# Recommendation tower on one core: layers 2, 0 and 1 of three tiles taken as blocks in one turn, the same chunks split

### Which function is being tuned?

```python
e = jnp.stack([tbl_f[ids[:, f]] for f in range(39)], axis=1)     # 1024 x 39 x 16, f32
x0 = xk = e
for idx, (W, b) in enumerate(((w0, b0), (w1, b1), (w2, b2))):    # W: 39 x fk x 128, fk = 39, 64, 64
    z = relu(einsum('bhd,bkd,hks->bsd', x0, xk, W) + b[None, :, None])
    if idx != 2:
        xk = z[:, :64, :]; direct.append(z[:, 64:, :])
    else:
        direct.append(z)
z = concatenate(direct, axis=1).sum(-1)                          # 1024 x 256
h = concatenate([z, dense_ctx], axis=1)                          # 1024 x 272
y = relu(relu(h @ W_top1 + b_top1) @ W_top2 + b_top2) @ W_top3   # 512, 256, 1
```

### What does the change do?

A turn t now takes layer 2 of tile t, layer 0 of tile t+3 and layer 1 of tile t+2, each as a block, one after another, on VectorE and on TensorE. Each layer keeps its units, and the same chunks are split. High and low parts have three places that belong to fixed units, the stacked half chunk of layer 1 has another PSUM bank, and 2a is formed in one instruction. The turns at the two ends leave out the tiles that do not exist.

```diff
-FORMED = (["0a", "0b", "1a", "1b", "1c", "1d", "1e"],
-          ["0a", "0b", "2b", "2a", "2c", "2d", "1a", "1b", "2e", "1c", "1d", "1e"],
-          ["2b", "2a", "2d", "2c", "2e"])
-HIGHS = (["0a", "1b", "1c", "1d", "1s"],
-         ["0a", "2b", "2d", "1b", "2s", "1c", "1d", "1s"],
-         ["2b", "2d", "2s"])
-OWN_LOWS = (["0a", "1c", "1s"],
-            ["0a", "2s", "1c", "1s"],
-            ["2s"])
-POOL_LOWS = (["1b", "1d"],
-             ["2b", "2d", "1b", "1d"],
-             ["2b", "2d"])
-TAKEN = (["0a", "0b", "1a", "1b", "1c", "1e", "1d", "1s"],
-         ["0b", "0a", "2a", "2c", "2b", "1a", "2d", "2e", "2s", "1b", "1c", "1e", "1d", "1s"],
-         ["2a", "2c", "2b", "2d", "2e", "2s"])
+AHEAD = (3, 2, 0)
+FIRST = -AHEAD[0]
+WHOLE = TILES - AHEAD[0]
+FORMED = ["2b", "2c", "2d", "2e", "2a", "0a", "0b", "1b", "1e", "1d", "1c", "1a"]
+HIGHS = ["2b", "2d", "2s", "0a", "1b", "1s", "1d", "1c"]
+OWN_LOWS = ["2s", "0a", "1s", "1c"]
+POOL_LOWS = ["2b", "2d", "1b", "1d"]
+TAKEN = ["2c", "2b", "2a", "2s", "2d", "2e", "0b", "0a", "1s", "1e", "1b", "1d", "1a", "1c"]
 RING = 4
-POOL_RING = 2
-def count(steps, t, unit=None, kinds=range(4), ago=0):
-    start, turn, end = steps
-    def of_kinds(units):
-        return sum(UNITS[u][0] in kinds for u in units)
+PARTS = {"0a": 0, "1c": 0, "2b": 1, "1b": 1, "2d": 2, "1d": 2}
+PLACES = 3
...
-        own_hi = sb("own_hi", [P, UNIT, TILE], F32R)
-        own_lo = sb("own_lo", [P, UNIT, TILE], F32R)
-        pool_hi = sb("pool_hi", [P, POOL_RING, UNIT, TILE], F32R)
-        pool_lo = sb("pool_lo", [P, POOL_RING, UNIT, TILE], F32R)
+        parts_hi = sb("parts_hi", [P, PLACES, UNIT, TILE], F32R)
+        parts_lo = sb("parts_lo", [P, PLACES, UNIT, TILE], F32R)
...
-        stacked_ps = ps[0:HALF, 7, :]
+        stacked_ps = {"1s": ps[0:HALF, 3, :], "2s": ps[0:HALF, 7, :]}
...
+            def turn(t, half, look_up=2):
                 low_parts(t, "2b")
-                gather(t + 3, 1 - half, EARLY, MIDWAY)
                 low_parts(t, "2d")
-                low_parts(t, "1b")
-                gather(t + 3, 1 - half, MIDWAY, SLOTS)
-                rows_free(t + 4, half)
-                low_parts(t, "1d")
-                gather(t + 4, half, 0, EARLY)
-            with pool.Fori(0, TILES - 5, 2) as t:
+                if look_up > 0:
+                    gather(t + 4, half, EARLY, SLOTS)
+                if there(t + 2):
+                    low_parts(t, "1b")
+                    low_parts(t, "1d")
+                if look_up > 1:
+                    rows_free(t + 5, 1 - half)
+                    gather(t + 5, 1 - half, 0, EARLY)
...
+            def turn(t, half, more=True):
+                for letter in "qrp":
                     reload_spread(t, letter, half)
-                if write:
-                    write_x0(t + 3, 1 - half, more)
-            with sp.Fori(0, TILES - 7, 2) as t:
-                reload(t, 0)
-                reload(t + 1, 1)
-            reload(TILES - 6, 0)
-            reload(TILES - 5, 1, more=False)
-            reload(TILES - 4, 0, more=False)
-            reload(TILES - 3, 1, write=False)
+                if there(t + 4):
+                    write_x0(t + 4, half, more)
+                    reload_rotations(t, half)
...
+            def products(t, unit, left, right):
+                before = units_of(FORMED, t - 1)
+                place = len(before) + units_of(FORMED, t).index(unit) - RING
                 if place >= 0:
-                    holder = units[place]
-                    ago = int(t is not START and place < len(FORMED[1]))
+                    holder = (before + units_of(FORMED, t))[place]
+                    ago = int(place < len(before))
                     if UNITS[holder][0] == NATIVE:
-                        dve.wait_ge(used[NATIVE], count(TAKEN, t, holder, [NATIVE], ago))
+                        dve.wait_ge(native_used, count(TAKEN, t, holder, of_kind(NATIVE), ago))
                     elif UNITS[holder][0] == OWN:
                         dve.wait_ge(own_lo_ready, count(OWN_LOWS, t, holder, ago=ago))
                     else:
                         dve.wait_ge(pool_lo_ready, count(POOL_LOWS, t, holder, ago=ago))
                     if holder[1] == "e":
                         dve.wait_ge(own_lo_ready, count(OWN_LOWS, t, holder[0] + "s", ago=ago))
...
+            def form2(t, half):
+                dve.wait_ge(x2_ready, 2 * (t + 1))
+                form(t, half, "2b", x2)
+                dve.wait_ge(x2_swapped, 4 * (t + 1))
+                for unit in ("2c", "2d", "2e", "2a"):
+                    form(t, half, unit, x2)
...
+            def turn(t, half):
+                two, zero, one = there(t), there(t + 3), there(t + 2)
+                if two:
+                    form2(t, half)
+                if zero:
+                    layer0(t, "0a")
+                if two:
+                    stacked_low_parts(t, "2s")
+                if zero:
+                    layer0(t, "0b")
+                if zero:
+                    low_parts(t, "0a")
+                if one:
+                    dve.wait_ge(x1_ready, 2 * (t + 3))
+                    form(t, half, "1b", x1)
+                    dve.wait_ge(x1_swapped, 4 * (t + 3))
+                    form(t, half, "1e", x1)
+                    form(t, half, "1d", x1)
+                    stacked_low_parts(t, "1s")
+                sum01(t)
+                if one:
+                    form(t, half, "1c", x1)
+                if two:
+                    sum2(t)
+                if one:
+                    form(t, half, "1a", x1)
+                    low_parts(t, "1c")
+            for unit in ("0a", "0b"):
+                layer0(-3, unit)
+            low_parts(-3, "0a")
             dve.wait_ge(x1_ready, 2)
-            for unit in ("1a", "1b", "1c", "1d"):
-                if unit == "1c":
-                    dve.wait_ge(x1_swapped, 4)
-                form(START, 0, 0, unit, x1)
-            low_parts(START, "1c")
-            form(START, 0, 0, "1e", x1)
-            dve.wait_ge(pool_lo_ready, 1)
-            def turn(t, half):
-                layer0(t, t + 1)
-                dve.wait_ge(x2_ready, 2 * (t + 1))
-                form_first(t, t, half)
-                dve.wait_ge(x2_swapped, 4 * (t + 1))
-                form(t, t, half, "2c", x2)
-                form(t, t, half, "2d", x2)
-                sum01(t)
-                dve.wait_ge(x1_ready, 2 * (t + 2))
-                form(t, t + 1, 1 - half, "1a", x1)
-                form(t, t + 1, 1 - half, "1b", x1)
-                form(t, t, half, "2e", x2)
-                dve.wait_ge(x1_swapped, 4 * (t + 2))
-                form(t, t + 1, 1 - half, "1c", x1)
-                stacked_low_parts(t, "2s")
-                form(t, t + 1, 1 - half, "1d", x1)
-                low_parts(t, "1c")
-                form(t, t + 1, 1 - half, "1e", x1)
-                sum2(t)
-            with dve.Fori(0, TILES - 2, 2) as t:
...
+                if start and layer == 0 and not at(t, FIRST):
+                    pe.wait_ge(x1_swapped, 4 * (t + 3))
+                elif start and layer == 1 and not at(t, -2):
+                    pe.wait_ge(x2_swapped, 4 * (t + 2))
+                elif start and layer == 2:
+                    pe.wait_ge(direct2_ready, t + 1)
...
+            for unit in units_of(TAKEN, FIRST):
+                contract(FIRST, unit)
+            keep_busy(5)
+            for t in (-2, -1):
+                for unit in units_of(TAKEN, t):
+                    contract(t, unit)
+            with pe.Fori(0, WHOLE) as t:
+                for unit in TAKEN:
+                    contract(t, unit)
+            for t in (WHOLE, WHOLE + 1):
+                for unit in units_of(TAKEN, t):
...
+            def turn(t, finish=True):
+                two, zero, one = there(t), there(t + 3), there(t + 2)
+                second = there(t + 1)
+                if one:
+                    factor1(t)
+                    direct0(t)
+                if two:
+                    high_parts(t, "2b")
+                    high_parts(t, "2d")
+                if one:
+                    factor1_swapped()
+                if two:
+                    high_parts(t, "2s")
+                if second:
+                    factor2(t)
+                if zero:
+                    high_parts(t, "0a")
+                if second:
+                    direct1(t)
+                    factor2_swapped(t)
+                if one:
+                    high_parts(t, "1b")
+                    high_parts(t, "1s")
+                    high_parts(t, "1d")
+                if two and finish:
+                    outputs2(t)
+                if there(t + 4):
+                    act.wait_ge(own_lo_ready, count(OWN_LOWS, t, "1s"))
+                    copy_rep(t + 4)
+                if one:
+                    high_parts(t, "1c")
...
+            for unit in units_of(TAKEN, TILES - 1):
+                contract(TILES - 1, unit)
```

(215 more changed lines are left out.)

244 lines of the change are left out of this document (87 added, 157 removed).

### What did one profiled run look like?

How to read it: one execution, slowest core, us unless ns; L and a number is a source line. 1 busy time by engine, 2 the same in 40 slices (tenths; PEclk the granted TensorE clock), 3 DMA queues, 4 the chain that set the end, 5 groups by cost and what they waited for, 6 DMA issues and landing times.

```text
span 1228.0 us, 14017 instructions
## 1 busy us (share of the span) xinstructions
PE 1195.4 (97%) x3894; PEld 731.6 (60%) x3894; DVE 1074.1 (87%) x695; ACT 781.4 (64%) x866; POOL 916.1 (75%) x457
## 2 busy tenths in 40 slices
PE   2899999999999999999999999999999999999999
PEld 1456666665666666566665666666556666665666
DVE  1789999999989999999999999999999999999973
ACT  1466666666666666666667666666766666676673
POOL 6687778778777877877787787778778778874540
PEclk9999999999999999999999999999999999999999
DMA  7997555566655456655556765555666555566000
GB/s 177 238 210 164 129 125 122 130 160 156 143 123 130 117 135 160 157 138 123 127 118 142 157 160 128 127 127 115 150 156 155 131 124 120 125 152 154 6 0 1
DMA packets 65547, 163.19 MB, mean 133 GB/s; under 512 B 20865, under 2 KB 38305, under 8 KB 53250
## 3 DMA queue, kind: packets, MB, share of 16 engines
q1 hardware_dynamic: 55298, 160.45, 54.9%
q0 software_dynamic: 10240, 2.64, 2.2%
HBM read 158.67 MB, written 4.20 MB: 133 GB/s over the span
## 4 chain that ended last, share of the span: by engine, by line
POOL 59%; issue 25%; PE 12%; DVE 1%; DMA 1%; ACT 1%; POOLq 0%; SPq 0%; DVEq 0%; ACTq 0%
POOL pool_lo L304 35%; POOL gathered L314 24%; PE ps L723 5%; PE ps L728 2%; PE ps L730 2%; PE ps L729 2%; DVE prod L537 1%; DMA x_rot<-x_rows 1%; PE ps L786 0%; ACT ps L821 0%; ACT pool_hi L824 0%; PE ps L788 0%; PE ps L787 0%; PE ps L796 0%; DMA gathered<-table,rows_sb 0%
## 5 line engine op out<-in xcount | busy, mean ns | idle before, releaser
L537 DVE TENSOR_TENSOR prod<-x_spread,ps 128x2048 f32<-128x2048 f32 (+1 forms) x416 | 723.3, 1790 | 101.0 <-ACT ps L821 72.5
L304 POOL TENSOR_TENSOR pool_lo<-prod,pool_hi 128x2048 fp32r<-128x2048 f32 x128 | 588.3, 4610 | 191.1 <-ACT pool_hi L824 190.7
L723 PE MATMUL ps<-prod,w_sb 128*128 128x512 f32 x1408 | 631.1, 593 | 0.5 <-DVE prod L537 0.5
L723 PEld LDWEIGHTS ps<-prod,w_sb 128*128 128x128 f32 x1408 | 266.5, 189 | 275.4 <-issue 252.0
L314 POOL DMA_INDIRECT gathered<-table,rows_sb x320 | 324.7, 1015 | 84.5 <-issue 79.0
L821 ACT ACTIVATE ps<-ps,b_sb 32x512 f32<-32x512 f32 (+1 forms) x384 | 248.1, 646 | 133.0 <-PE ps L713 114.8
L824 ACT ACTIVATE pool_hi<-prod 128x2048 fp32r<-128x2048 f32 x128 | 245.0, 1914 | 132.6 <-DVE prod L537 132.6
L728 PE MATMUL ps<-pool_lo,w_hi 128*128 128x512 f32 x512 | 230.3, 450 | 4.6 <-POOL pool_lo L304 0.8
L729 PE MATMUL ps<-pool_hi,w_lo 128*128 128x512 f32 x512 | 200.1, 391 | 0.0
L730 PE MATMUL ps<-pool_hi,w_hi 128*128 128x512 f32 x512 | 200.0, 391 | 0.0
L824 ACT ACTIVATE own_hi<-prod 128x1536 fp32r<-128x1536 f32 x64 | 108.7, 1698 | 83.7 <-DVE prod L537 83.7
(11 more groups left out here) (61 smaller groups left out, 457.8 us busy)
## 6 DMA issues: line engine op xcount, KB each, us to landing
x_spread<-x_rows SPq DMA_DIRECT2D x256, 256.0 KB, 5.8
x_rot<-x_rows SPq DMA_DIRECT2D x32, 768.0 KB, 8.0
x_rot<-x_rows SPq DMA_DIRECT2D x32, 576.0 KB, 5.2
x_spread<-x_rows SPq DMA_DIRECT2D x128, 128.0 KB, 2.8
x_rot<-x_rows SPq DMA_DIRECT2D x32, 256.0 KB, 8.4
x_rep<-x_rows SPq DMA_DIRECT2D x32, 192.0 KB, 2.9
x_rot<-x_rows SPq DMA_DIRECT2D x32, 192.0 KB, 5.3
gathered<-table,rows_sb POOLq DMA_INDIRECT x320
```

The costliest lines, as they stand in the source:

```text
L304: nc.gpsimd.tensor_tensor(pool_lo[:, i, 0:end - first, :], prod[:, slot(t, unit), 0:end - first, :], pool_hi[:, i, 0:end - first, :].bitca ...
L537: last = nc.vector.tensor_tensor(prod[0:rows, slot(t, unit), c - first:c - first + m, :], left(rows, c, m), right(rows, c, m), ALU.mult)
L723: mm = nc.tensor.matmul(out_ps, w_native[rows, c - native_first, :], prod[rows, slot(t, unit), c - first, :], start=begin, stop=finish)
```

### How long did it take before?

| | before |
|---|---|
| time, median of 3 | 1229.76 us |
| the profiled execution: its own time / its span | 1229.84 us / 1228.0 us |
| PE (TensorE matmul) busy | 1195.4 us, 97% |
| DVE (VectorE) busy | 1074.1 us, 87% |
| POOL (GpSimd) busy | 916.1 us, 75% |
| ACT (ScalarE) busy | 781.4 us, 64% |
| PE busy, 100 to 1140 us | 1036.3 of 1040 us |
| granted TensorE clock | 1.00 of full from 60 us on |

### What did the forecast say?

TensorE was taken to bound the loop, with a new ring wait making each turn 2.0 us longer. 1229.8 us + 58 us over 29 full turns + 5 us for start and end gave about 1293 us, range 1265 to 1315.

### Faster or slower?

The edit cost 9.4% of the run time.

The changed kernel takes 1344.89 us (median of four runs, 1343.66 to 1346.06) against 1229.54 us before: a ratio of 1.0938, 95% interval 1.0919 to 1.0957. It is slower by 115 us. The profiled execution has a span of 1342.5 us, against 1228.0 us, so 114.5 us are to be found in the traces.

A forecast was written before the change was run, and what follows sets the result against it.

The forecast's parts named there:

- TensorE bounds the loop before: Loop of the kernel before: a turn takes 35.96 us, nearly all matmuls, at most about 0.4 us waits for GpSimd.
- The ring wait of 1b on 2e: VectorE forms 1b only after TensorE finishes 2e: 7.60 us of work against 5.49 us, so TensorE stands 2.1 us plus handovers.
- two handovers: Between TensorE and VectorE around the ring wait: an estimated 0.3 us of standing added in each turn.
- It swallows the old waits: In each turn the new wait absorbs about 0.4 us of waits for GpSimd's low parts: 35.96 - 0.4 + 2.4 = 38.0 us.
- 5 us for the start and the end together: First tiles, with layer 0 run alone twice behind rotation loads, and the lone layer 2 near the end may cost 5 us.
- layer 0 alone and its loads: In the first tiles layer 0 runs alone twice in a row behind loads of its rotations; part of the 5 us.
- VectorE has slack for the rest of its turn, and the ring's other waits come out with time to spare: Beyond the wait of 1b on 2e, VectorE and the four-place ring were to cost nothing more in a turn.
- The other side of the prediction: TensorE's backlog or early low parts hide the ring wait; only the old waits go, about 1217 us; chance of faster 0.07.

### Why the direction was right and the size was half

The main cause of the 115 us is a wait that goes round between VectorE and TensorE. VectorE's ring of products has four places, and in the new order the unit 1b (products of layer 1) is formed four places behind 2e (products of layer 2), so it waits until TensorE has taken 2e. TensorE has then only layer 0 (5.5 us) to do before it needs 1s, the odd half chunk of layer 1, which VectorE makes after 1b, 1e and 1d (7.5 us). TensorE stood 2.14 us in each of 28 turns, and a turn took 38.28 us instead of 35.93: 65.8 us. The half clock that follows this stall took 13.6 us more, a start with less overlap about 28 us, and the end about 7 us.

- **TensorE bounds the loop before: right.** A turn was 35.96 us and nearly all of it matmuls.
- **The ring wait of 1b on 2e: right in place, and close in size.** The prediction had 2.4 us of standing and a turn of 38.0 us; the trace shows 2.14 us ahead of 1s and a turn of 38.28 us. The 0.3 us that it put in for two handovers had no run behind it; they took 0.17 us (0.11 us from the end of 2e to 1b, 0.06 us from the subtraction to 1s). Three runs pin the wait. With 2e taken earlier by TensorE the stall at 1s was gone and the time fell from 1345 to 1294 us. With TensorE's order kept and 2a formed before 2e, so that 1b stood four places behind 2a, it fell to 1297 us. With the order of ScalarE's copies alone changed nothing moved (1345.2 us).
- **"It swallows the old waits": not so, and this is 0.3 us a turn.** The prediction took off 0.4 us for the waits on GpSimd's low parts. The row that it cites counts 1.2 us of weight loads and does not show the 0.4; TensorE's starts do: in the kernel before, eight f32 records and the first matmul of a low part behind them took 4.08 us at one place of the turn, and 3.66 us where nothing was waited for. In the changed kernel about 0.3 us are still lost to a low part of GpSimd in a turn at full clock. This is why the turn is 38.28 us and not 38.0 us, about 8 us over the loop.
- **The step that failed: the sum put 5 us for the start and the end together and nothing for the clock.** It had 58 us for the loop and 5 us for the ends, 63 us, where 115 were measured. Of the 52 us that were missing, 30 are the ends, 13.6 the clock and about 8 the turn.
- **The ends were the larger miss: they were 35 us.** Layer by layer, the first tiles have little to overlap with. TensorE idled five times for 24.8 us in all up to 103 us (3.9 us in the kernel before), and from 50 to 70 us its clock was 0.75, where before it was 1.00. The prediction named layer 0 alone and its loads; it did not count that 1s waits for VectorE in the start too (5.8 us), and that GpSimd gathered one tile more before the first low parts. With those low parts put ahead of that gather, VectorE's wait of 8.0 us was gone, the first full turn came 8.0 us earlier and the kernel took 1339.4 us. What made up the other 20 us of the start (waits for VectorE, the low clock) and the 7 us of the end was read from the trace and was not tried one by one.
- **The clock was put at nothing: it cost 13.6 us.** In ten of the 28 turns the granted clock fell to 0.50 right after the stall and stayed low until about 4 us later, 1.4 us lost each time. With two spare matmuls put into the stall the clock stayed at 1.00 through the loop, every turn took about 38.28 us, and the time fell by 15.5 us. Why it fell in these ten turns and not in the others stays open. The page "TensorE: Matmul & The Clock Gate" of the Trainium skill, section "HAM oscillation — how this bites in real kernels", tells of a kernel whose matrix engine waits about 3 to 5 us for a transfer in each step of a loop: it is throttled again, and the next step starts cold. The trace here agrees that a wait is followed by the low clock, 0.50 after the stall, and differs in that a wait of 2.14 us was enough, in ten of 28 turns.
- **"VectorE has slack for the rest of its turn, and the ring's other waits come out with time to spare": so in the loop of this kernel, but by 1.0 us only, and not in the start.** In the start a ring wait did cost: VectorE stood 8.0 us for the low part of 1b before it could form 1a. In the loop, with the ring wait on 2e cut, a second loop of 37.3 us held the turn: eight gathers in a row, the write and load of rows, ScalarE's copy of them, the high part of 1c behind that copy, and VectorE's next turn. With that high part put ahead of the copy as well, the turn was 36.0 us, that of the kernel before, and the time 1263.3 us: 81.6 us less than the changed kernel, near the 79.4 us that the longer turns and the half clock had cost. The 34 us left are nearly all in the two ends.
- **The other side of the prediction, 1217 us if the ring wait hid, was not reached.** With both loops cut a turn was still 36.0 us, so the old waits were not won, and the ends remained. The order by blocks was not faster than the mixed one in any run here.

### What carries over to other kernels?

When two engines work through the same units in different orders over a ring, write down for each wait what the other engine has left to do between releasing a place and needing the result; if the work behind the wait is longer, the difference stands in every turn, however much slack either engine has by its busy share. After a loop is found, look for the next longest one: when the loop of 38.3 us was cut, one of 37.3 us showed. A stall of the matrix engine can cost more than its length by the clock that follows: here 13.6 us on top of the longer turns. A deeper pipeline over tiles has its price in the start, here about 28 us, and that should be counted wait by wait.

### What did the runs show of the hardware?

A stall of 2.14 us in 38.28 us was enough for the granted clock to fall to 0.50 in ten of 28 turns, although TensorE was busy for nearly all of the rest of each turn. With two spare matmuls in the stall, and so 0.42 us of standing left in each turn, it stayed at 1.00 through the loop; so it did with 2e taken before 2d, where TensorE stood 1.15 to 1.42 us at another place in 25 turns. The matmuls put in to fill the stall made the kernel 15.5 us faster.
